# The eleventh gate and up step with the weights moving, its blocks turned by one DMA, and three down outputs together

**Trace summary.** How to read it: one execution, slowest core, us unless ns; L and a number is a source line. 1 busy time by engine, 2 the same in 40 slices (tenths; PEclk the granted TensorE clock), 3 DMA queues, 4 the chain that set the end, 5 groups by cost and what they waited for, 6 DMA issues and landing times.

```text
span 585.4 us, 8020 instructions
## 1 busy us (share of the span) xinstructions
PE 576.1 (98%) x2950; PEld 310.5 (53%) x2950; DVE 479.6 (82%) x1056; ACT 176.3 (30%) x227; POOL 45.8 (8%) x77
## 2 busy tenths in 40 slices
PE   8999998999999999999999999999999999999998
PEld 7658863464544645455454644446454464544454
DVE  5998995778997789796897979977899778996862
ACT  2273344221431324213431224303153121431110
POOL 2444100100001000010000100000000100000000
PEclk9999999999999999999999999999999999999999
DMA  8999998873146332553227333263333600141112
GB/s 303 272 213 215 213 213 173 338 186 97 36 89 219 98 90 44 123 176 99 90 45 189 108 90 99 54 179 101 97 98 60 173 18 18 36 113 59 37 36 73
DMA packets 78763, 72.70 MB, mean 124 GB/s; under 512 B 65168, under 2 KB 65424, under 8 KB 77840
## 3 DMA queue, kind: packets, MB, share of 16 engines
q1 hardware_dynamic: 73824, 55.33, 33.9%
q0 software_dynamic: 4912, 17.04, 14.6%
HBM read 65.54 MB, written 8.39 MB: 126 GB/s over the span
## 4 chain that ended last, share of the span: by engine, by line
PE 87%; DMA 9%; DVE 2%; issue 1%; POOL 1%; another core or an unknown queue 0%; SPq 0%; ACT 0%
PE ps_gate L625 21%; PE ps_up L625 21%; PE ps_down L632 11%; PE ps_misc L632 11%; PE ps_misc L511 10%; DMA w_down<-down_main 8%; PE ps_misc L543 7%; PE ps_up L600 1%; PE ps_gate L605 1%; DMA ctx_sb<-ctx 1%; PE ps_gate L600 1%; DVE w_down L968 1%; PE ps_down L641 1%; POOL w_down L359 1%; PE ps_up L543 1%
## 5 line engine op out<-in xcount | busy, mean ns | idle before, releaser
L625 PE MATMUL ps_gate<-w_gate,qT 128*128 128x512 bf16 x560 | 132.3, 379 | 0.0
L625 PE MATMUL ps_up<-w_up,qT 128*128 128x512 bf16 x560 | 132.3, 379 | 0.0
L412 ACT ACTIVATE act_sb<-ps_gate,fac 128x512 f32<-128x512 f32 x80 | 54.8, 686 | 251.4 <-DVE hmag L957 132.0
L625 PEld LDWEIGHTS ps_gate<-w_gate,qT 128*128 128x128 bf16 x560 | 54.7, 98 | 68.3 <-issue 3.8
L900 DVE SCALAR_TENSOR_TENSOR act_sb<-ps_up,fac,act_sb 128x512 f32<-128x512 f32 x80 | 59.9, 749 | 37.1 <-PE ps_up L625 32.0
L625 PEld LDWEIGHTS ps_up<-w_up,qT 128*128 128x128 bf16 x560 | 54.8, 98 | 66.2 <-issue 3.4
L632 PE MATMUL ps_down<-w_down,hq 128*128 128x512 bf16 x336 | 77.1, 379 | 2.5 <-DMA w_down<-down_main 2.3
L632 PE MATMUL ps_misc<-w_down,hq 128*128 128x512 bf16 x315 | 72.6, 379 | 0.0
L939 DVE SCALAR_TENSOR_TENSOR act_sb<-hmag,act_sb 128x512 f32<-128x512 bf16 (+1 forms) x88 | 59.5, 676 | 0.8
L331 POOL TENSOR_TENSOR rstd<-veps,nhalf 128x1 f32<-128x1 f32 x32 | 25.8, 807 | 434.9 <-DVE veps L799 434.9
L632 PEld LDWEIGHTS ps_down<-w_down,hq 128*128 128x128 bf16 x336 | 32.4, 98 | 40.6 <-issue 4.6
(11 more groups left out here) (128 smaller groups left out, 535.5 us busy)
## 6 DMA issues: line engine op xcount, KB each, us to landing
x_row<-x SPq DMA_DIRECT2D x16, 512.0 KB, 4.2
out<-x_row SPq DMA_DIRECT2D x14, 512.0 KB, 7.2
xT<-x_t SPq DMA_DIRECT2D x6, 1024.0 KB, 6.7
ctxT<-ctx_t SPq DMA_DIRECT2D x12, 512.0 KB, 4.7
ctx_sb<-ctx SPq DMA_DIRECT2D x6, 1024.0 KB, 5.0
w_gate<-gate_main POOLq DMA_DIRECT2D x10, 512.0 KB, 21.5
w_up<-up_main POOLq DMA_DIRECT2D x10, 512.0 KB, 24.1
w_down<-down_main POOLq DMA_DIRECT2D x10, 512.0 KB, 41.9
```

The source lines that it names most:

```text
L412: act.activation(act_sb[:, p % 2, :], ps_gate[p % 2][:, :], ACT.Silu, scale=fac[:, 2:3]).then_inc(s_silu, 1)
L625: m = pe.matmul(bank[p % 2][:, :].rearrange("p (a n) -> p a n", a=2), qT[:, w, k, t * P:(t + 1) * P], wt[:, 2 * n:2 * n + 2, k, :], start= ...
```

**Starting point.**

- median of three executions: 585.4 us (585.29 to 586.35)
- the profiled execution: 587.2 us, span 585.4 us
- TensorE busy: 576.1 us (98%)
- VectorE busy: 479.6 us (82%)
- ScalarE busy: 176.3 us (30%)
- chain that ended last: TensorE 87%, DMA 9%, VectorE 2%

**Reference program.**

```python
def _fake_quant_fp8_linear(x, w_q, in_scale, w_scale):
    x_q = jnp.clip(x / in_scale, -448.0, 448.0)
    x_dq = x_q.astype(jnp.float8_e4m3fn).astype(jnp.float32) * in_scale
    return jnp.einsum('bsh,ih->bsi', x_dq, w_q * w_scale)
...
gate_out = _fake_quant_fp8_linear(x, gate_w, ...)      # inner width 2752
up_out = _fake_quant_fp8_linear(x, up_w, ...)
hidden = jax.nn.silu(gate_out) * up_out
return _fake_quant_fp8_linear(hidden, down_w, ...)     # back to 1024
```

**Change tried.** In rows 1 to 7 the eleventh step becomes like the others: a tile of tokens is stationary and the 192 weight columns move, for each of two tiles, so its result has tokens on the partitions. Silu and the first product become one operation of 384 columns. The clip becomes two operations that write the block to a fixed slot in three pieces of 128 columns (one for each tile, and one for the last 64 columns of both), and one DMA transpose turns the three. The down outputs 0, 1 and 2 are made together, output 3 after them.

```diff
@@ SyncE: the turn of a hidden block
-                n, t = divmod(p, TT)
-                sp.dma_start_transpose(hq[:, 4 * n:4 * n + 4, t * P:(t + 1) * P], hmag[:, p % HSLOTS, :])\
-                    .then_inc(s_ht[p], 16)
+                if p < FULL:
+                    n, t = divmod(p, TT)
+                    sp.dma_start_transpose(hq[:, 4 * n:4 * n + 4, t * P:(t + 1) * P], hmag[:, p % HSLOTS, :])\
+                        .then_inc(s_ht[p], 16)
+                else:
+                    sp.dma_start_transpose(hq[:, :, :].rearrange("p k (t n) -> p (k t) n", n=P)[:, 40:43, :],
+                                           hmag[:, HSLOTS - 1, 0:SEQ + P]).then_inc(s_ht[p], 16)
@@
-                for p in range(5, FULL):
+                for p in range(5, PAIRS):
                     turn_h(b, p)
@@ TensorE: wide_product
-                if p == FULL:
-                    product(b, p, w)
-                    return
...
+                else:
+                    for t in range(TT):
+                        for k in range(KD):
+                            m = pe.matmul(bank[p % 2][:, t * TAIL:(t + 1) * TAIL], qT[:, w, k, t * P:(t + 1) * P],
+                                          (w_gate_tail, w_up_tail)[w][:, k, :], start=(k == 0), stop=(k == KD - 1))
@@ TensorE: the down outputs
-            def down(b, groups):
-                if 0 in groups:
-                    pe.wait_ge(s_out, NG * b)
+            def down_three(b):
+                pe.wait_ge(s_out, NG * b)
                 for k in range(KI - 1):
-                    if k % 4 == 0 and k < 2 * FULL and groups != (3,):
-                        pe.wait_ge(s_ht[k // 2 + groups[0] // HALVES], 16 * b)
-                    if 0 in groups and k == 2 * FULL:
-                        pe.wait_ge(s_hq, PAIRS * b + PAIRS)
-                    for g in groups:
-                        down_step(b, g, k, k == 0 and 0 in groups, k == KI - 2 and 0 not in groups)
+                    if k % 4 == 0 and k < 2 * FULL:
+                        for t in range(TT):
+                            pe.wait_ge(s_ht[k // 2 + t], 16 * b)
+                    if k == 2 * FULL:
+                        pe.wait_ge(s_ht[FULL], 16 * b)
+                    for g in range(NG - 1):
+                        down_step(b, g, k, k == 0, False)
+                down_tails(b, 0, False, True)
+
+            def down_last(b):
+                for k in range(KI - 1):
+                    down_step(b, NG - 1, k, False, k == KI - 2)
@@ TensorE: a row
-                down(b, (0, 1))
                 if following:
                     pe.wait_ge(s_x1, NG * a + NG)
-                down_tails(b, 0, True, False)
+                down_three(b)
                 if following:
                     down_tails(b, 1, True, False)
+                    down_last(b)
                 else:
                     last_tails()
-                down(b, (2,))
-                if following:
-                    down(b, (3,))
-                else:
                     for c in range(2):
...
@@ VectorE: hidden_clip, eleventh block
+                dve.wait_ge(s_ht[p - HSLOTS + 1], 16 * b)
+                of_tile = magnitude(b, p).rearrange("p (t n) -> p t n", t=TT)
+                for to, of in ((slice(0, SEQ), slice(0, P)), (slice(SEQ, SEQ + P), slice(P, TAIL))):
+                    last = dve.tensor_scalar(hmag[:, HSLOTS - 1, to].rearrange("p (t n) -> p t n", t=TT),
+                                             of_tile[:, :, of], FP8_MAX, -FP8_MAX, ALU.min, ALU.max)
+                last.then_inc(s_hq, 1)
@@ VectorE: residual2
-                dve.wait_ge(s_down, NG if first(b) else NG * b + g + 1)
+                dve.wait_ge(s_down, NG if first(b) else NG * b + max(g + 1, NG - 1))
```

More of the change, by code:

```diff
@@ L165, in gated_xattn_ffn @@
         s_hq = sem("hidden_quantised")
-        s_ht = [sem(f"hidden{p}_turned_by_dma") for p in range(FULL)]
+        s_ht = [sem(f"hidden{p}_turned_by_dma") for p in range(PAIRS)]
         s_down = sem("down_done")
@@ L410, in silu @@
                     act.wait_ge(s_hq, PAIRS * b + p - 1)
-                if p < FULL:
-                    act.activation(act_sb[:, p % 2, :], ps_gate[p % 2][:, :], ACT.Silu,
+                if p < FULL or not first(b):
+                    n = 2 * SEQ if p < FULL else SEQ + P
+                    act.activation(act_sb[:, p % 2, 0:n], ps_gate[p % 2][:, 0:n], ACT.Silu,
                                    scale=fac[:, 2:3]).then_inc(s_silu, 1)
@@ L622, in wide_product @@
                 wt, bank, done = ((w_gate, ps_gate, s_gate), (w_up, ps_up, s_up))[w]
[L623 to L627, removed]
+                if p < FULL:
+                    n, t = divmod(p, TT)
+                    for k in range(KD):
+                        m = pe.matmul(bank[p % 2][:, :].rearrange("p (a n) -> p a n", a=2),
+                                      qT[:, w, k, t * P:(t + 1) * P], wt[:, 2 * n:2 * n + 2, k, :],
+                                      start=(k == 0), stop=(k == KD - 1))
+                else:
+                    for t in range(TT):
+                        for k in range(KD):
+                            m = pe.matmul(bank[p % 2][:, t * TAIL:(t + 1) * TAIL], qT[:, w, k, t * P:(t + 1) * P],
+                                          (w_gate_tail, w_up_tail)[w][:, k, :], start=(k == 0), stop=(k == KD - 1))
                 m.then_inc(done, 1)
@@ L897, in hidden_product @@
                 dve.wait_ge(s_up, PAIRS * b + p + 1)
-                if p < FULL:
-                    v = act_sb[:, p % 2, :]
-                    dve.scalar_tensor_tensor(out=v, in0=ps_up[p % 2][:, :], scalar=fac[:, 3:4], in1=v,
+                if p < FULL or not first(b):
+                    v = act_sb[:, p % 2, 0:width(p)]
+                    dve.scalar_tensor_tensor(out=v, in0=ps_up[p % 2][:, 0:width(p)], scalar=fac[:, 3:4], in1=v,
                                              op0=ALU.mult, op1=ALU.mult).then_inc(s_h, 1)
@@ L920, in slot_free @@
                 elif b >= 2 and p != FULL % HSLOTS:
-                    dve.wait_ge(s_ht[7 if p == 3 else 8 + p], 16 * b - 16)
+                    dve.wait_ge(s_ht[FULL if p == HSLOTS - 1 else 8 + p], 16 * b - 16)
             def hidden_exponent(b, p):
@@ L942, in rounded @@
             def rounded(b, p):
-                if first(b) or p == FULL:
+                if first(b):
                     return hq[:, 2 * p:2 * p + 2, :].rearrange("p a n -> p (a n)")[:, 0:width(p)]
@@ L947, in hidden_subtract @@
             def hidden_subtract(b, p):
-                if p == FULL and not first(b):
-                    dve.wait_ge(s_down, NG * b)
                 need(at["sum"])
@@ L956, in hidden_clip @@
                 need(at["rounded"])
-                dve.tensor_scalar(rounded(b, p), rounded(b, p), FP8_MAX, -FP8_MAX, ALU.min, ALU.max).then_inc(s_hq, 1)
+                if p < FULL or first(b):
+                    dve.tensor_scalar(rounded(b, p), rounded(b, p), FP8_MAX, -FP8_MAX, ALU.min, ALU.max)\
+                        .then_inc(s_hq, 1)
+                    return
+                dve.wait_ge(s_ht[p - HSLOTS + 1], 16 * b)
[4 more added lines that the diff above has]
+                last.then_inc(s_hq, 1)
             def row_exponent(a, j):
```

**Forecast.** The prediction took TensorE to bound the kernel where the change acts: 0.18 us saved per eleventh step, 1.3 us over seven rows, from a start of 585.4, gave 584.2 us, between 583.3 and 585.6.

**Outcome.** The edit hardly moved the run time (-0.23%).

Over twenty executions of each kernel the changed one takes 584.53 us (583.54 to 585.45) and the one before 586.09 us (585.05 to 587.27). The ratio is 0.9977, with a 95% interval of 0.9970 to 0.9984, so the change makes the kernel faster by about 1.35 us (the two medians differ by 1.56).

What follows compares the result with a forecast made beforehand.

Steps and rivals of the forecast that it cites:

- TensorE bounds the rows: Where the change acts, TensorE is busy for 98% of the span, so its own time and any new waits count.
- The step: Eleventh step: 32 matmuls of 192 columns at 83 ns, 2.66 us instead of 2.84, saving 0.18 us.
- The sum: Total over seven rows: the eleventh step's saving of 0.18 us gives 1.3 us.
- No gain from the order of the down outputs: Down outputs: the same matmuls in another order, with no saving counted.
- That the new waits do not bite: Down matmuls needing the eleventh block come after 60 others, at about 450; VectorE finishes it at 443.94, a turn takes some 3 us.
- one product in place of three "about pays": VectorE: the first product in one operation instead of three about pays for the second clip.
- A possible 0.2 us in the last row: Last row: three outputs now end together, close to the last store, which may cost 0.2 us.
- The rival, a pile-up of DMA turns: Turn queue: 2.6 us pile-up, TensorE waits about 1 us in six rows, about 590 us; chance of slower overall 0.12.

**Why the prediction was right, and which terms were off.**

The main cause is TensorE's change between array shapes. In the kernel before, the eleventh step ran whole-array matmuls, then eight pairs of 64-column matmuls on the two halves, then the whole array again, in 2.84 us. The new step keeps the whole array throughout, so in each of seven rows two changes of shape are gone. With the old step kept, but its pairs replaced by eight whole-array matmuls of the same 256 columns (which leaves out up's last 64 columns) and nothing else changed, the step took 2.62 us and the kernel 584.52 us against 585.98. With the pairs done in two visits, so that the shape changes four times, the step took 3.08 us and the kernel 587.57 us. That is about 0.11 us for each change: (2.84 - 2.62) / 2, and (3.08 - 2.62) / 4, in which a little is the eight pairs more. At each change the first weight load begins only with its matmul, where with the whole array kept it begins 0.11 us ahead. "Mode switching requires drain" is what the Trainium skill states of a change of tiling mode (TensorEngine Tiling (Array Packing), Key Properties). The trace agrees: with the pairs in two visits, the time from the last pair to the next whole-array matmul is 0.15 us where pairs follow each other at 0.06. What the array does in that time no trace shows.

- **TensorE bounds the rows: right.** Before and after, it fills a middle row wholly (70.27 and 70.05 us busy), so what the step loses the row loses.
- **The step, forecast at 2.66 us and a gain of 0.18: right within 0.02 us.** It measured 2.64 us, and 0.20 us less than the step before. The pitch for 192 columns (from the start of one matmul to the next), put halfway between those of 128 and 256 columns at 83 ns, measured 82.5 ns. The forecast gave the lost changes of shape as the reason but no price for them; the two runs above show the reason and the price.
- **The sum: a little low.** Forecast were 1.3 us over seven rows; the trace has 0.22 us in each, 1.5 us, and the timed runs about 1.35 us. That the absolute forecast of 584.2 us came within 0.33 us is in part luck: it stood on a start of 585.4, whereas twenty runs put the kernel before at 586.09 and the one after at 584.53 us, and the low start and the low gain partly cancel.
- **No gain from the order of the down outputs: right for the order by itself.** With the old step kept and only the new order put in, the kernel took 585.89 us against 585.98, and a row 70.26 us.
- **That the new waits do not bite: right, but because of the order.** The forecast counted 60 matmuls between the step and the first one that needs the block turned (transposed) by the DMA, which is so only with three outputs made together, and did not say what the old order would do. There it is 40, or 8.6 us, while the block lands 8.7 us after the step's end (turn issued at 441.63, 2.3 us to landing, step ended at 435.26). With the new step and the old order, the weight load waits for that DMA in six rows, a row lasts 70.15 us, and the kernel takes 585.18 us. So about half of what the step saves would be lost; the three outputs together keep it.
- **On VectorE, one product in place of three "about pays" for clipping in two operations: too small.** The product went from 0.48 + 0.72 to 0.61 us, and the two clips take 0.33 us where one took 0.26. With that, VectorE's busy time in a middle row fell from 59.59 to 58.86 us. It is off the path, and the time does not show it.
- **A possible 0.2 us in the last row, where three outputs end together before the last store: did not come.** From the last row's first gate to the end of the span it is 59.05 us before (526.35 to 585.40) and 58.86 after (524.24 to 583.10), 0.19 us less and so nearly the gain of a middle row. From the last VectorE operation to the end of the span it is 2.8 us in both kernels (582.59 to 585.4, 580.28 to 583.1).
- **The rival, a pile-up of DMA turns behind the hidden block's, so that TensorE waits 1 us for the next row's input in six rows: did not come.** The list of waits after has none of TensorE for a turned input; the last quantised block is ready at 450.60 and the up step that needs it begins at 455.76, 5.16 us later, where it was 4.7 us before (452.94 to 457.64).

**What to carry to other kernels.**

Where TensorE is the bound, look at the starts of matmuls at each change between the whole array and a part of it: here pairs on two halves streamed as many columns as the whole array does (0.11 us for 256 in both), and the price was the way in and out. With the remainder laid out so that the shape stays, this step cost its columns alone; which operand moved made no difference (2.64 and 2.62 us). When a remainder goes a longer way to its consumer, as through a DMA turn, put the consumer's other work ahead of it: here twenty matmuls more in front were worth half of the gain.

**What the runs showed of the hardware that was not expected.**

The clearest was how alike the changes of shape are: about 0.11 us each, with two and with four of them in a step, whether 128 or 256 columns move in between. The same loss still stands in the kernel after at the tails of the down outputs. Here are the last whole-array stretch and the tails of row 5, by windows (length, then busy time of PE, PEld, DVE, ACT and POOL, granted clock, DMA share, GB/s):

```profile
435.26:448.95 13.69, 13.69 (x65) 6.08 (x64) 13.45 (x24) 4.95 (x5) 0.00 (x0) 1.00 0.33 65
448.95:449.49 0.54, 0.54 (x5) 0.12 (x5) 0.54 (x2) 0.00 (x0) 0.00 (x0) 1.00 0.00 0
```

The second stretch, with two pairs of 512 columns, takes 0.54 us, where two matmuls at the usual 0.216 us would be 0.43. That is the way out alone; the way in stands at the end of the first stretch, as the starts show:

```profile
448.64 0.38 PE L640 MATMUL ps_misc<-w_down,hq 128*128 128x512 bf16 x1
448.95 0.39 PE L649 MATMUL ps_down<-w_down,hq 64*128 64x512 bf16 x1
449.18 0.38 PE L649 MATMUL ps_down<-w_down,hq 64*128 64x512 bf16 x1
449.49 4.71 PE L640 MATMUL ps_misc<-w_down,hq 128*128 128x512 bf16 x21
```

From the last whole-array matmul to the first pair, and from the second pair to the whole array, it is 0.31 us each time, about 0.09 more than 0.216. So the tails lose about 0.2 us in a row, here with the array halved by rows (64*128) instead of columns. PE counts as busy throughout, so the loss is seen in the distances between starts and not in the busy share. What the tails would gain from a layout that keeps the shape was not tried.
